# Cross attention: loads of the next batch issued one per head pair, value tiles ahead of a key piece

**Profiler page.** The page is one execution under the profiler, slowest core; times in us unless marked ns, Lnnn a source line. Parts: engine busy times, 40 slices in busy tenths (PEclk is TensorE's granted clock), DMA queues, the critical chain, the costliest instruction groups (busy, mean ns, idle before and its releaser), DMA issues. The chain is left out here.

```text
span 1489.2 us, 27916 instructions
## 1 busy us (share of the span) xinstructions
PE 1279.2 (86%) x11594; PEld 816.5 (55%) x11594; DVE 903.6 (61%) x1363; ACT 840.6 (56%) x1006; POOL 70.6 (5%) x39
## 2 busy tenths in 40 slices
PE   5899799799799798997999838949845689999995
PEld 3455455455455454554555424727525478888883
DVE  5437547457457366475575514533468788999992
ACT  3447557467467475575676632601205468888882
POOL 0000000000000000000000000001002101221110
PEclk9999999999999999999999958975877789999998
DMA  6525735634655645647254562491014369999991
GB/s 237 139 39 101 152 60 96 158 73 92 141 76 106 150 92 134 103 92 162 51 104 81 97 186 86 130 204 35 1 36 185 133 245 349 370 369 359 370 312 43
DMA packets 310381, 221.43 MB, mean 149 GB/s; under 512 B 233808, under 2 KB 268240, under 8 KB 310096
## 3 DMA queue, kind: packets, MB, share of 16 engines
q1 hardware_dynamic: 307392, 211.87, 53.1%
q0 software_dynamic: 2848, 7.60, 2.7%
HBM read 149.18 MB, written 16.78 MB: 111 GB/s over the span
## 5 line engine op out<-in xcount | busy, mean ns | idle before, releaser
L656 PE MATMUL x_ring<-ctx_s,wk_s 128*128 128x402 f16 x1536 | 277.1, 335 | 5.8 <-DVE ctx_s L122 2.7
L656 PE MATMUL x_ring<-wv_s,ctx_s 128*128 128x512 f16 (+1 forms) x1248 | 280.3, 379 | 0.0
L1467 DVE SCALAR_TENSOR_TENSOR e_w<-e_raw,e_w 128x2048 f16<-128x2048 f32 x90 | 204.0, 2284 | 27.7 <-ACT e_w L1463 27.7
L656 PEld LDWEIGHTS x_ring<-ctx_s,wk_s 128*128 128x128 f16 x1536 | 150.3, 98 | 124.8 <-issue 5.6
L656 PEld LDWEIGHTS x_ring<-wv_s,ctx_s 128*128 128x128 f16 (+1 forms) x1248 | 123.4, 99 | 139.9
L596 DVE CUSTOM_DVE_ANT_0 x_prob<-x_prob,x_mask 128x1601 f32<-128x1601 f32 x64 | 116.8, 1825 | 103.6 <-issue 103.6
L1463 ACT ACTIVATE e_w<-e_raw 128x2048 f16<-128x2048 f32 x90 | 169.5, 1902 | 0.0
L1675 PE MATMUL e_ps<-e_outT,e_w 128*128 128x128 f16 x2880 | 165.5, 220 | 2.6 <-DVE e_w L1467 1.4
L1675 PEld LDWEIGHTS e_ps<-e_outT,e_w 128*128 128x128 f16 x2880 | 163.4, 99 | 3.3 <-DVE e_w L1467 1.6
L656 PE MATMUL x_ps_s<-x_kT,x_q_s 128*128 128x402 f16 x768 | 153.8, 353 | 11.2 <-issue 9.2
L495 ACT ACTIVATE x_prob<-x_ps_s,x_shift 128x1608 f32<-128x1608 f32 x64 | 102.4, 1601 | 86.2 <-PE x_ps_s L656 86.0
(11 more groups left out here) (247 smaller groups left out, 1235.2 us busy)
## 6 DMA issues: line engine op xcount, KB each, us to landing
e_raw<-in_w SPq DMA_DIRECT2D x90, 1024.0 KB, 7.5
ctx_raw<-in_ctxT SPq DMA_DIRECT2D x32, 804.0 KB, 6.7
x_mask_raw<-in_mask SPq DMA_DIRECT2D x16, 400.2 KB, 10.1
x_probT<-x_prob_s SPq DMA_TRANSPOSE x128, 4.0
scratch_k_rel<-p_x SPq DMA_DIRECT2D x8, 256.0 KB, 4.3
scratch_k_rel<-p_attnT SPq DMA_DIRECT2D x8, 256.0 KB, 4.3
scratch_q_rel<-p_x SPq DMA_DIRECT2D x8, 256.0 KB, 4.1
k_rel<-scratch_k_rel POOLq DMA_DIRECT2D x2, 1024.0 KB, 13.8
```

The lines of the kernel that those rows point to most:

```text
L656: last = nc.tensor.matmul(out, a(i), b(j), start=(start and n == 0), stop=(stop and n == 2))
L1467: self.nc.vector.scalar_tensor_tensor(out=self.part(n, 1), in0=self.raw[:, n % RAW], scalar=W_SCALE, in1=self.part(n, 0), op0=ALU.mult, op ...
```

**Timings so far.**

| | before |
|---|---|
| time, median of 3 runs | 1494.58 us (1492.98 to 1496.24) |
| profiled execution, its own time / its span | 1491.01 / 1489.2 us |
| TensorE (PE) matmul busy | 1279.2 us, 86% of the span |
| VectorE (DVE) / ScalarE (ACT) busy | 903.6 / 840.6 us |
| PE idle before the PV matmuls (0 to 900 us) | 66.2 us: 46.0 by the transposing DMA, 12.9 by the value tile on DVE, 7.4 issue |
| PE idle before the score matmuls | 11.2 us: 9.2 issue, 2.0 by the key piece on DVE |
| landing of a transposing DMA, median / longest | 4.0 / 12.2 us |
| landing of a context piece (804 KB) / mask half (400 KB), median | 6.7 / 10.1 us |

**Computes.**

```python
def _L0_xattn_ref(Q, K, V, mask, ...):           # K = V = ctx_1024, (8, 1601, 512)
    q = _split_heads(Q @ WQ_w.T + WQ_b)
    k = _split_heads(K @ WK_w.T + WK_b)
    v = _split_heads(V @ WV_w.T + WV_b)
    scores = jnp.einsum('bhqd,bhkd->bhqk', q, k) / jnp.sqrt(jnp.float32(D_K))
    scores = jnp.where(mask == 0, jnp.float32(1e-09), scores)
    attn = jax.nn.softmax(scores, axis=-1)
    out = jnp.einsum('bhqk,bhkd->bhqd', attn, v)
    out = out.transpose(0, 2, 1, 3).reshape(Q.shape[0], -1, D_MODEL)
    return out @ WO_w.T + WO_b
```

**Patch.** SyncE issues the next batch's context pieces 0, 1 and 2 after the high-half transpose of head pairs 0, 1 and 2, and queries and mask after that of pair 3, where before all six loads were issued ahead of pair 0. In the second head pair of every batch but the first, value tiles 11 and 12 are projected before key piece 3 of chunk 1, where before they came after it.

```diff
@@ batch_steps
     else:
         out = (iteration(0, keys_of(1, 1) + values_of(9) + keys_of(1, 2) + values_of(10))
-               + iteration(1, keys_of(1, 3) + values_of(11, 12)))
+               + iteration(1, values_of(11, 12) + keys_of(1, 3)))
@@ cross_attention, block.sync, body
-                    if a.more:
-                        for j in range(SLOTS):
-                            sp.wait_ge(ctx_ready[j if j else NC - 1], b + 1)
-                            load_context(sp, io, keep, b + 1, j, j)
-                        sp.wait_ge(q_ready, b + 1)
-                        small(b + 1)
-                        sp.wait_ge(mask_ready, b + 1)
-                        mask(b + 1)
                     for p in range(NP):
                         if p or not a.first:
                             turn(a, p - 1, 1)
                         turn(a, p, 0)
                         if p == 1 and not a.first:
                             store(a)
+                        if p < SLOTS and a.more:
+                            sp.wait_ge(ctx_ready[p if p else NC - 1], b + 1)
+                            load_context(sp, io, keep, b + 1, p, p)
+                        if p == SLOTS and a.more:
+                            sp.wait_ge(q_ready, b + 1)
+                            small(b + 1)
+                            sp.wait_ge(mask_ready, b + 1)
+                            mask(b + 1)
                         if p == 4:
```

**Outcome.** Faster: a run takes 2.7% less time than it did.

| | before | after |
|---|---|---|
| time, median | 1495.41 us (4 runs, 1492.98 to 1497.54) | 1454.73 us (4 runs, 1451.63 to 1458.44) |
| ratio after / before | | 0.973, 95% interval 0.9701 to 0.9758 |
| profiled execution, its own time / its span | 1491.01 / 1489.2 us | 1454.06 / 1452.3 us |
| PE matmul busy | 1279.2 us | 1268.6 us |
| PE idle before PV (0 to 900 us) | 66.2 us, 46.0 of it by the transposing DMA | 36.4 us, 26.6 of it by the transposing DMA |

What follows compares the result with a forecast made beforehand. TensorE was taken to set the pace between 60 and 880 us, so the waits that open or close decide. The sum 34 + 6 + 7 - 18 = 29 us less gave 1466 us, range 1451 to 1478.

Steps and rivals of the forecast that it cites:

- The waits at the batch starts go, 34 us: At six batch starts, the product's waits for the last pair's low-half transpose, queued behind six loads, vanish: 34 us less.
- The clock gives back 6 us: After four 7.5 us waits at batch starts, the slower way to the next wait, about 1.6 us each, goes: 6 us.
- Value tiles ahead of the key piece, 7 us: Pair 0's product loses its 1.69 us wait; the next scores wait 0.6 us, partly hidden: seven times 1.1, 7 us.
- The price at pair 3, 18 us: Queries and mask delay pair 3's low transpose by 2.4 us; its product waits about 2.6 us, seven times: 18 us lost.
- Pairs 0 to 2 lose little: One load between high and low transposes should cost pairs 0 to 2 little, as pair 4's product waits only 0.22 us.
- The rival: All four pairs' products wait behind loads, 1.9 us each, 28 times: 53 us against 47 gained, about 1501 us; slower 0.04.

**Why the prediction was right, and which of its terms were mis-sized.**

The main cause: the first product with the values in each batch belongs to the last head pair of the batch before, and the transposing DMA that brings the low half of that pair's probabilities stood in SyncE's queue behind six loads, 3.3 MB, of the next batch. TensorE waited for it at six batch starts, 34.0 us in all (7.73, 7.51, 2.68, 7.47, 0.97, 7.63), and its clock stayed low for 3 to 6 us after each of the four long waits. With the loads issued one per pair, behind the transposes that come first, none of these waits is left. With the loads moved alone the kernel took 1467.3 us against 1490.6; with the loads left in place but five of the six cut to 16 rows, 1453.1 us in one run; with all six moved together behind one more transpose, 1498.1 us in one run, because the next product then waited 7.1 to 8.1 us instead.

- *The waits at the batch starts go, 34 us.* They went, all of them; the sixth, estimated at 7.5, measured 7.63. The prediction counted late issue and late landing together as one wait. With the loads cut to 16 rows the wait of 7.51 us shrank to 0.25, and 6.1 of the 7.3 us that went were the landing behind the loads' data.
- *The clock gives back 6 us.* The mechanism was right, the size too small, as one of the four starts stood for all. The product takes 2.26 us instead of 1.31 at all four long waits, but the scores behind it 2.7 to 3.9 instead of 2.2. The way to pair 0's product is 14.9, 13.9, 13.7 and 14.4 us long, against 12.3 after the two short waits: 7.8 us together. After the seven new waits of about 2 us the clock stays at 1.00.
- *Value tiles ahead of the key piece, 7 us.* The mechanism was right, the size too small: pair 0's product lost its wait of 1.69 us, and the scores behind it wait 0.34 us, not the estimated 0.6. Six times 1.35 and once 1.14 (1.41 less 0.27 in the last batch) are 9.2 us. The forecast also rounded down: seven times 1.1 is 7.7. With the order of the tiles changed alone the batches gained 8.1 us up to the seventh.
- *The price at pair 3, 18 us.* The wait came where it was forecast, in seven batches, and at no other pair that loads. This term was mis-sized: 13.6 us in all instead of 18. The forecast took the issue of queries and mask, 3.3 us, as delay in full but for the 0.9 us that one load costs. It took 1.9 to 3.0 us and began before the low half was ready, so that the transpose went out 1.0 to 1.8 us after its half. From there to the product it was 6.9 to 7.3 us, much as behind the single load at pair 4 in the kernel before (7.1).
- *Pairs 0 to 2 lose little.* They lose nothing, and pair 4's waits (0.22, 0.54 and 0.30 us before) are gone.

The rows behind the second point, from the kernel before: the product and the scores after the wait of 7.51 us, then three stretches of the same time (busy time of PE, PEld, DVE, ACT and POOL, granted clock, DMA share, GB/s). The granted clock is 0.50, the 1.2 GHz level, in the two microseconds after the wait, and 1.00 from 294 us on.

```profile
288.95 2.26 PE L656 MATMUL x_ps_o<-x_v,x_probT 128*128 128x64 f16 x39 [7.51 <-DMA x_probT<-x_prob_s]
291.02 2.89 PE L656 MATMUL x_ps_s<-x_kT,x_q_s 128*128 128x402 f16 x12
```

```profile
289.00:291.00 2.00, 2.00 (x39) 2.00 (x40) 0.00 (x0) 0.00 (x0) 0.00 (x0) 0.50 1.18 240
291.00:294.00 3.00, 3.00 (x18) 1.60 (x16) 0.00 (x0) 0.62 (x3) 0.00 (x0) 0.76 0.19 36
294.00:297.00 3.00, 3.00 (x18) 1.58 (x17) 1.41 (x2) 2.15 (x2) 0.00 (x0) 1.00 0.02 5
```

With the measured sizes the sum is 34.0 + 7.8 + 9.2 + 1.1 - 13.6 = 38.5 us. Up to the first key pieces after pair 1 of the seventh batch, without what comes later, it is 34.0 + 7.8 + 8.1 + 0.8 - 12.0 = 38.7 us, and that instruction starts 38.7 us earlier in the profile. The spans of the two profiles differ by 36.9, as the last batch, which loads nothing, waits about 2 us more in all than before: what the new order gained there was not kept.

The medians differ by 40.7 us, against 28.6 forecast, and the measured time lies near the lower end of the range. The 3.8 us between spans and medians are not explained by a step of the prediction. The profiled execution of the kernel before (1491.0 us) was shorter than each of its four timed runs (1493.0 to 1497.5), and runs of one kernel spread by 5 to 12 us. Part of that can lie in the stages behind cross attention, which took 593.6 us in one profile and 604.7 in another.

The rival, that all four pairs wait behind the loads, 1.9 us each, fell: only pair 3 waits. One load of 804 KB between a pair's two transposes fits into the time that the pair leaves, at pairs 0, 1, 2 and 4.

**What to carry to other kernels.**

When small urgent transfers and large prefetches share one DMA queue, ask of each urgent one how many bytes were issued ahead of it, and how long before its data is needed. A prefetch that has a whole batch of time can be cut into pieces and issued right behind urgent transfers whose consumers still have slack; moving the whole bundle behind the next transpose only chose another victim here (waits of 7.1 to 8.1 us at the next product). Price each place by its slack: one load cost nothing at three pairs, and a slightly larger group (queries and two mask halves, 0.93 MB against 0.80) cost about 2 us at the fourth.

**What the runs showed that was not expected.**

- Issuing was not the main cost of the loads ahead of the urgent transpose. Six issues delayed it by 3.5 us even when the loads were small, and the product waited 0.25 us; with the full data the transpose took 11.1 us from issue to use instead of 5.1.
- A wait of about 2 us does not always leave the clock alone. In the changed kernel it stayed at 1.00 after all seven waits at pair 3 (1.5 to 2.3 us). With the loads moved alone, three of the same seven waits (1.87, 2.05 and 2.23 us) were followed by a lower clock, 0.53 in the two microseconds after the second, where the product took 2.18 us instead of 1.31; after one of 2.62 us it stayed at 1.00. So the price at pair 3 was larger there than the waits alone.
- Two kernels with the same instructions in the self attention and the experts differed by 11 us in these stages, at a granted clock of 0.61 against 0.50 in one stretch of 40 us. So of the 14 us between the medians of the kernel before and of the one with the value tiles moved alone, some 6 need not come from the place that was changed; a point in the trace right behind that place (8.1 us gained) is the better measure of a part this small. Why the clock differs there was not tried.
